# Attention and mixture of experts on one core: one block in place of four, stacks loaded earlier, router steps closer, 39 expert tiles

### Which function is being tuned?

```python
# x (32,128,128), ctx (32,128,96), 16 heads of 8, 8 experts of 128 -> 512 -> 128, top 2
def xattn(query, kv, ...):
    q = (query @ Wq + bq) ...; k = (kv @ Wk + bk) ...; v = (kv @ Wv + bv) ...
    attn = softmax(clip(einsum('bhqd,bhkd->bhqk', q, k) * D ** -0.5, -1e4, 1e4))
    attn = where(any(isnan(attn)), 1 / Nkv, attn)
    return einsum('bhqk,bhkd->bqhd', attn, v).reshape(B, Nq, Cq) @ Wo + bo
def ffn(x, ...):
    P = softmax(x @ Wg); mask = top-2 one-hot; P_norm = P * mask / (sum(P * mask) + 1e-9)
    h = gelu(einsum('bsd,edf->ebsf', x, W1) + b1)
    return einsum('ebsd,bse->bsd', einsum('ebsf,efd->ebsd', h, W2) + b2, P_norm)
x = x + tanh(g_xattn) * xattn(layernorm(x), ctx)
x = x + tanh(g_ffn)   * ffn(layernorm(x))
```

### What does the change do?

All engines run one program without a meeting point; buffers of the experts and of the final stage lie in tiles of the attention. Stacks are cleared whole, two pairs at the start by VectorE and GpSimd and two by GpSimd during the projections, and pairs 0 to 3 are loaded by the projections' SyncE pipeline. Context tiles have three buffers and are loaded two groups ahead. The router's steps follow the attention step sooner (layer norm at lag 2 in place of 6, scatter at 6 in place of 12), and the last group of four is made two groups of two. The padding stores are shared by two queues. The weights of the first two tiles are loaded before the last rows are scattered, and a small Gelu stands ahead of the experts. There are 39 tiles, and an answer's row is its position times 32 plus its sequence, so that four sequences of a position lie together.

```diff
-    NT = 2 * T // TP + E
+    NT = 2 * T // TP + E - 1
-    XB, TB, WB = 2, 8, 4
+    XB, CB, TB, WB = 2, 3, 8, 4
...
+        def clear_keys(e, i):
+            e.tensor_copy(kst[i][:, :, :].rearrange("p h n -> p (h n)").bitcast(F32),
+                          minus_col[:, 0:1].to_broadcast([P, H * S])).then_inc(filled[i], 1)
+        def clear_queries(e, i):
+            e.memset(qst[i][:, :, :].bitcast(F32), 0.0).then_inc(filled[i], 1)
...
+            def first_keys(b, k, g):
+                if b % 2 == 0 and b // 2 < 2:
+                    load_key_stack(sp, b // 2)
+                elif b in (4, 5):
+                    load_key_stack(sp, b - 2)
...
-            pipeline(sp, [(-1, load), (2, store_key), (1, store_value), (3, store_query)], NG, XB)
+            pipeline(sp, [(-2, load), (2, store_key), (1, store_value), (3, store_query),
+                          (6, store_bias), (5, first_keys), (5, first_queries)], NG, XB)
...
-            pipeline(v, [(1, norm), (2, key_parts), (0, stats), (3, query_parts)], NG, XB)
+            pipeline(v, [(0, stats), (3, query_parts), (2, key_parts), (0, norm),
+                         (4, bias_parts), (9, expert_bias_copy)], NG, XB)
...
-            pipeline(gp, [(2, key_third), (0, rstd), (3, query_third)], NG, XB)
+            pipeline(gp, [(0, rstd), (3, query_third), (2, key_third), (0, fill), (1, pad_rows)], NG, XB)
...
-        U_RSTD, U_X2, U_X2T, U_LG, U_POS, U_SCAT = 6, 7, 8, 9, 11, 12
+        SIZE = [GB] * (NG - 1) + [GB // 2] * 2
+        UPTO = [sum(SIZE[:g + 1]) for g in range(len(SIZE))]
+        U_RSTD, U_X2, U_X2T, U_LG, U_POS, U_SCAT = 2, 2, 3, 4, 5, 6
...
+            act.wait_ge(s_pex, NR)
+            act.activation(gelu_ready[:, :], eps[:, 0:1], ACT.Gelu)
...
-        with nc.Block() as block:
-            @block.sync
-            def _(sp):
-                attend_sync(sp)
-                sp.wait_ge(s_ends, 1)
-                for e in range(E):
...
+        def pad_ends(q, experts):
+            q.wait_ge(s_ends, 1)
+            for e in experts:
...
-                gp.iota(stage[i][:, :, :, ROW_C], [[S, GB], [T, 2]], base=(i - SG) * GT, channel_multiplier=1, **exact).then_inc(s_stage0, 1)
+                gp.iota(stage[i][:, :, :, ROW_C], [[1, GB], [T, 2]], base=(i - SG) * GB, channel_multiplier=B, **exact).then_inc(s_stage0, 1)
...
+            sp.wait_ge(s_table, 1)
+            sp.wait_ge(s_z, 2 * B)
+            weights(0)
+            weights(1)
+            sp.wait_ge(s_pad, 16 * E)
+            sp.wait_ge(s_idle, 16)
+            for i in range(SG):
+                sp.wait_ge(s_scat[i], scattered(NR - SG + (i - NR) % SG))
+            sp.wait_ge(s_table, 2)
+            for t in range(NT):
+                rows(t)
+                if t >= 2:
+                    weights(t)
...
-                        sp.dma_start(y12[k][:, n, :, :], answer[bass.ds(b * GT + n * T, GT), :].rearrange("(b s) d -> s b d", s=S)).then_inc(s_y12[k], 16)
+                    sp.dma_start(y12[k][:, n, :, :], answer[bass.ds(n * T, T), :].rearrange("(s b) d -> s b d", b=B)[:, bass.ds(b * GB, GB), :]).then_inc(s_y12[k], 16)
...
         with nc.Block() as block:
             @block.sync
             def _(sp):
+                project_sync(sp)
+                attend_sync(sp)
+                pad_ends(sp, range(0, E // 2))
+                experts_sync(sp)
+                answers_sync(sp)
```

More of the change, by code:

```diff
@@ L163, in build @@
         qk_in = [sem(f"qk_in{i}") for i in range(QKB)]
+        filled = [sem(f"filled{i}") for i in range(QKB)]
         def load_query_stack(sp, pair):
-            h = pair % QKB
+            h, g = pair % QKB, pair * 2 // GB
+            if pair < QKB:
+                sp.wait_ge(filled[h], 2)
+            sp.wait_ge(q_out[g % XB], 16 * (GB // 2) * (g // XB + 1))
             sp.dma_start(qst[h][0:QK_ROWS, :, :].rearrange("r h n -> r (h n)"),
@@ L193, in build @@
[L193 to L201, removed]
@@ L202, in build @@
-        bo_s = at("bo_s", [1, NP3, D], BF16)
+        wq_raw = sb("wq_raw", [P, D])
+        wk_raw = sb("wk_raw", [C + 1, D])
+        cin = [sb(f"cin{i}", [P, GB, C]) for i in range(CB)]
+        st1 = [sb(f"st1_{i}", [P, GB, 6]) for i in range(XB)]
+        mv1 = [sb(f"mv1_{i}", [P, GB, 2]) for i in range(XB)]
+        ve1 = [sb(f"ve1_{i}", [P, GB]) for i in range(XB)]
+        rs1 = [sb(f"rs1_{i}", [P, GB]) for i in range(XB)]
+        xn = [sb(f"xn{i}", [P, GB, D]) for i in range(XB)]
+        xnT = [sb(f"xnT{i}", [P, GT]) for i in range(XB)]
@@ new lines, in build @@
+        cT = [sb(f"cT{i}", [C + 1, GT]) for i in range(XB)]
+        qfull = [sb(f"qfull{i}", [P, GT]) for i in range(XB)]
+        rest = [[sb(f"rest{a}{i}", [P, GT]) for a in range(2)] for i in range(XB)]
+        parts = [[sb(f"parts{a}{i}", [P, NP3, GT], BF16) for a in range(2)] for i in range(XB)]
+        vp = [sb(f"vp{i}", [P, GB, H, VW]) for i in range(XB)]
+        nan_sum = sb("nan_sum", [P, 1])
+        b1raw = sb("b1raw", [E * FT, P])
+        bo_raw = sb("bo_raw", [1, D])
+        bo_rest = sb("bo_rest", [1, D])
@@ L216, in build @@
         s_split = sem("s_split")
-        s_bparts = sem("s_bparts")
         s_bst = sem("s_bst")
-        s_bld = sem("s_bld")
-        x_in = [sem(f"x_in{i}") for i in range(XB)]
+        x_in = [sem(f"x_in{i}") for i in range(CB)]
         s_stat = sem("s_stat")
@@ L611, in build @@
-        stage = [at(f"stage{i}", [P, GB, 2, QW]) for i in range(SG)]
-        KT = T // TP + 1
-        iota_k = at("iota_k", [1, KT])
-        iota_t = at("iota_t", [1, NT])
-        n_e = at("n_e", [1, E])
-        n_cmp = at("n_cmp", [1, E, KT])
-        tiles = at("tiles", [1, E])
-        gap = at("gap", [1, E])
-        t_end = at("t_end", [1, E])
-        ones_e = at("ones_e", [1, E])
-        passed = at("passed", [1, NT, E])
-        moved = at("moved", [1, NT, E])
-        moved_by = at("moved_by", [1, NT])
@@ new lines, in gates_scalar, with constants_vector @@
+        def gates_scalar(act):
+            act.wait_ge(s_late, 16 * len(late_loads))
+            act.activation(tg[:, :], gate[:, :], ACT.Tanh).then_inc(s_tg, 1)
+        def constants_vector(v):
+            v.memset(minus_col[:, :], 0.0).then_inc(s_vconst, 1)
+            v.wait_ge(s_vconst, 1)
+            v.memset(minus_col[M_ROW0:M_ROW0 + NP3, :], MINUS_ONES).then_inc(s_vconst, 1)
+            v.memset(zeros_b[:, :], 0.0).then_inc(s_vconst, 1)
+            v.memset(ones_b[:, :], 1.0).then_inc(s_vconst, 1)
+            for i in range(XB):
+                v.memset(cT[i][C:C + 1, :], 1.0).then_inc(s_vconst, 1)
+                v.memset(vp[i][:, :, :, DH:VW], 1.0).then_inc(s_vconst, 1)
+            clear_queries(v, 0)
+            v.wait_ge(s_vconst, 2)
+            clear_keys(v, 0)
+            v.wait_ge(s_const, N_FIRST)
+            v.tensor_copy(ident_b[:, :], ident[:, :]).then_inc(s_vconst, 1)
@@ new lines, in constants_tensor @@
+        def constants_tensor(pe):
+            pe.wait_ge(s_const, N_FIRST)
+            pe.wait_ge(s_vconst, N_VCONST)
+            pe.wait_ge(s_ordered, 3)
+            pe.wait_ge(s_load, SMALL)
+        vst = [sb(f"vst{i}", [P, 2, H * VW]) for i in range(2)]
+        mx = [sb(f"mx{i}", [P, H]) for i in range(2)]
+        mm = [sb(f"mm{i}", [P, NP3, H]) for i in range(2)]
+        mrow = [sb(f"mrow{i}", [NP3 * H, S], BF16) for i in range(2)]
+        zE = [sb(f"zE{i}", [P, H * S]) for i in range(2)]
@@ new lines, in build @@
+        oS = sb("oS", [P, BANK])
+        rsum = sb("rsum", [P, H])
+        on = sb("on", [P, D])
+        oT = sb("oT", [P, S])
+        st2 = [sb(f"st2_{i}", [P, 6]) for i in range(2)]
+        mv2 = [sb(f"mv2_{i}", [P, GB, 2]) for i in range(2)]
+        ve2 = sb("ve2", [P, GB])
+        rs2 = [sb(f"rs2_{i}", [P, GB]) for i in range(2)]
+        nm2 = [sb(f"nm2_{i}", [P, GB]) for i in range(2)]
+        x2T = sb("x2T", [P, GT])
+        lg = sb("lg", [P, GB, E])
+        lmax = sb("lmax", [P, GB])
@@ new lines, in build @@
+        dl = sb("dl", [P, GB, E])
+        pex = sb("pex", [P, GB, E])
+        diff = sb("diff", [P, GB, E, E])
+        earlier = sb("earlier", [P, GB, E, E])
+        above = sb("above", [P, GB, E, E])
+        standing = sb("standing", [P, GB, E])
+        onehot = sb("onehot", [P, GB, 2, E])
+        sel = sb("sel", [P, GB, E], BF16)
+        row12 = sb("row12", [P, GB, 2, E])
+        a12 = sb("a12", [P, GB, 2, E])
+        zsum = sb("zsum", [P, GB])
+        pm = sb("pm", [P, GB, 2])
+        ssum = sb("ssum", [P, GB])
@@ new lines, in build @@
+        den = sb("den", [P, GB])
+        rden = sb("rden", [P, GB])
+        slot = sb("slot", [P, GB, E])
+        s12 = sb("s12", [P, GB, 2])
+        idx = [sb(f"idx{i}", [P, GB, 2], U32) for i in range(SG)]
+        stage = [sb(f"stage{i}", [P, GB, 2, QW]) for i in range(SG)]
+        KT = T // TP + 1
+        iota_k = sb("iota_k", [1, KT])
+        iota_t = sb("iota_t", [1, NT])
+        n_e = sb("n_e", [1, E])
```

(144 more changed lines are left out.)

611 lines of the change are left out of this document (265 added, 346 removed).

### What does the profiler show before the change?

How to read it: one execution, slowest core, us unless ns; L and a number is a source line. 1 busy time by engine, 2 the same in 40 slices (tenths; PEclk the granted TensorE clock), 3 DMA queues, 4 the chain that set the end, 5 groups by cost and what they waited for, 6 DMA issues and landing times. The chain is left out here.

```text
span 537.7 us, 11446 instructions
## 1 busy us (share of the span) xinstructions
PE 369.2 (69%) x3759; PEld 308.3 (57%) x3761; DVE 307.6 (57%) x851; ACT 223.6 (42%) x422; POOL 261.7 (49%) x354
## 2 busy tenths in 40 slices
PE   1568702369889989889887310499999999998000
PEld 0335402256667767767665210399999999998000
DVE  7688677427788898888865450134343443433044
ACT  2354510045677676666676300154443444433000
POOL 3366521023534687776868674035445455455100
PEclk9998865559999999898898655599999999999555
DMA  5188566715453465454110123567767777762187
GB/s 145 44 251 237 163 196 170 185 55 142 118 137 108 134 158 139 134 146 135 53 47 21 41 78 94 162 202 207 219 207 212 221 206 210 221 209 78 35 236 213
DMA packets 91887, 80.27 MB, mean 149 GB/s; under 512 B 14930, under 2 KB 80950, under 8 KB 89526
## 3 DMA queue, kind: packets, MB, share of 16 engines
q1 hardware_dynamic: 79200, 50.58, 33.8%
q10 hardware_dynamic: 8022, 19.39, 12.9%
q0 software_dynamic: 4608, 9.58, 5.4%
HBM read 56.65 MB, written 22.87 MB: 148 GB/s over the span
## 5 line engine op out<-in xcount | busy, mean ns | idle before, releaser
L1389 POOL DMA_INDIRECT answer_rows<-y,dest x80 | 76.6, 957 | 92.5 <-issue 68.3
L1334 ACT ACTIVATE hidT<-sc,bias 128x256 f32<-128x256 f32 x160 | 64.6, 471 | 79.8 <-PE sc L1301 79.8
L1313 PEld LDWEIGHTS bank<-w2t,hidT 128*128 128x128 f32 x640 | 77.5, 192 | 2.1
L1313 PE MATMUL bank<-w2t,hidT 128*128 128x128 f32 x640 | 77.8, 275 | 0.0
L1301 PE MATMUL sc<-xT,w1t 128*128 128x256 f32 x320 | 77.0, 385 | 0.0
L941 DVE TENSOR_REDUCE mx<-sc 128x8 f32<-128x1024 f32 x64 | 75.1, 1214 | 1.1 <-PE sc L746 1.1
L910 ACT ACTIVATE zE<-sc,lift,alive 128x1024 f32<-128x1024 f32 x64 | 73.5, 1200 | 4.9 <-PE sc L759 4.8
L1120 POOL DMA_INDIRECT queue_rows<-stage,idx x64 | 63.1, 985 | 23.1 <-issue 23.1
L1147 POOL TENSOR_SCALAR zE<-zE 128x1024 f32<-128x1024 f32 x64 | 58.1, 909 | 29.7 <-ACT zE L910 28.3
L746 PE MATMUL sc<-kst,qst 96*128 96x128 bf16 x512 | 42.5, 233 | 29.4 <-DVE bank L1223 18.2
L1301 PEld LDWEIGHTS sc<-xT,w1t 128*128 128x128 f32 x320 | 58.8, 194 | 6.5
(11 more groups left out here) (154 smaller groups left out, 565.7 us busy)
## 6 DMA issues: line engine op xcount, KB each, us to landing
w1t<-in_L_ffn_W SPq DMA_DIRECT2D x40, 256.0 KB, 2.9
w2t<-in_L_ffn_W SPq DMA_DIRECT2D x40, 256.0 KB, 3.4
qst<-q_parts ACTq DMA_DIRECT2D x14, 576.0 KB
kst<-k_parts ACTq DMA_DIRECT2D x42, 192.0 KB
xt<-queue_rows SPq DMA_DIRECT2D x40, 132.0 KB, 2.3
y<-answer_rows SPq DMA_DIRECT2D x16, 256.0 KB, 3.9
k_parts<-parts SPq DMA_DIRECT2D x16, 192.0 KB, 2.6
q_parts<-parts SPq DMA_DIRECT2D x16, 192.0 KB, 2.5
```

Source lines behind the costliest of these rows:

```text
L1313: i = pe.matmul(y_ps[p][:, j * D:(j + 1) * D], hidT[p][:, f, j * P:(j + 1) * P], w2t[t % WB][:, f, :], start=(f == 0), stop=(f == FT - 1))
L1334: i = act.activation(hidT[p][:, f, :], h_ps[p][f // 2][:, (f % 2) * TP:(f % 2 + 1) * TP], ACT.Gelu, bias=bias[t % TB][:, f:f + 1])
L1389: gp.indirect_dma_start(out=answer, out_offset=bass.IndirectOffsetOnAxis(ap=dest[k][:, j:j + 1], axis=0), in_=y[k][:, j, :], in_offset=Non ...
```

### How fast was the old version?

| stretch of the span, us | what runs | PE busy, us | DVE busy, us | granted clock | DMA GB/s |
|---|---|---|---|---|---|
| 0 to 60 | projections | 32.44 | 46.41 | 0.97 | 175 |
| 60 to 90 | their end, first stack loads | 7.65 | 20.50 | 0.63 | 162 |
| 90 to 110 | first products, maxima under way | 8.48 | 9.83 | 0.50 | 167 |
| 120 to 200 | attention steps | 70.74 | 66.68 | 1.00 | 131 |
| 280 to 340 | last steps, last router groups | 18.43 | 21.86 | 0.64 | 56 |
| 400 to 500 | expert tiles | 95.38 | 38.81 | 0.99 | 189 |
| 500 to 510 | no tile left | 0.00 | 0.00 | 0.50 | 13, 12 |
| 515 to 538 | final additions | 0.00 | 9.50 | 0.50 | 228 |

### Faster or slower?

New time over old: 0.9533, so faster.

The changed kernel took 515.1 us (median of four, 511.39 to 517.88) against 539.8 us for the kernel before in the same rounds: a ratio of 0.9533 with a 95% interval of 0.9458 to 0.9607. It is faster, but by half of the 49.8 us that were forecast, and it lies above the range of 478 to 509 us. The profiled execution took 516.83 us, with a span of 514.8 us.

A forecast was written before the change was run, and what follows sets the result against it. TensorE was taken to set the pace between the seams, with the change acting on the seams, where it waits. 23 - 2 + 17 + 3.8 + 4 + 4 = 49.8 us takes 540.4 to about 491 us, range 478 to 509.

The forecast's parts named there:

- the attention steps keep their pace: Attention steps: no change in pace, though a router chain packed into fewer steps may cost 2 us.
- The rival: Packed router chain stalls in-order engines in all 32 attention steps, 1.8 us each: 58 us back, 549 us; slower, chance 0.03.
- Start to second product: Kernel start to second attention product: earlier statistics and stack loads bring it to 88 us from 110.87, 23 us less.
- the crowding by loads: In the projections: added stack loads crowd them, one reason the gain to the second product is no larger; no own size.
- Last router group: Last router group to first expert tile: only four scatters, about 5 us, follow the weights; first product 17 us earlier.
- Tiles: Expert tiles: 3.85 us each, so one tile fewer than 40 gives 3.8 us.
- Behind the last tile: From 500.15 to 508.51 us only landing and the block's end are left; 4 us of it counted as gone.
- Final stage: The final 29 us move data at 228 GB/s; with four rows together, 4 us less.

### Why was the prediction wrong?

**The main cause.** The forecast had the attention steps keep their pace, with 2 us for the router packed into fewer steps. That step failed: from the second product of sequence 0 to the last residual the kernel took 207.1 us in place of 190.0. These are 15 of the 27 us by which the profiled executions gained less (22.9 us) than the forecast 49.8. The change put GpSimd's reciprocal root of the second layer norm behind its two clamps of the exponentials and left VectorE's shift, which waits for the root, ahead of VectorE's own clamp. In every fourth step VectorE stood 1.6 to 2.0 us, and the clamp that TensorE's product with the values waits for stood behind it; those steps took 6.9 to 8.1 us in place of 5.2 to 5.4. With VectorE's shift moved behind the maxima of the next step, and the norm and router behind it one step later but as packed as they were, the kernel took 502.5 us in place of 515.1, and the stretch 190.6 us. With the root alone put behind the clamps, the kernel before took 554.7 us in place of 541.5. Both directions show about 13 us. With the root ahead of the clamps and the norm one step later the time stayed at 516.2 us, as GpSimd's clamps then waited behind the root. So in this packed order the trip has to stand ahead of neither clamp.

**The rival was named, with the wrong size.** The forecast gave as its way to a slower kernel that the packed router stalls the engines in every attention step, by 1.8 us each, 58 us in all. The mechanism is the right one, and the forecast gave it 0.03 and left it out of the sum. These steps grew by 1.6 to 2.9 us (the longest of them with some 3 us at half clock), but that is one step in four, and the kernel stays faster. That it is one in four could be read ahead of any run: the root runs once per group of four sequences, and in GpSimd's loop it moved from ahead of the two clamps to behind them.

**Start to second product: 14.6 us sooner, 23 forecast.** The statistics did begin 8.0 us sooner, at 8.09 us, and the first product came at 73.47 us in place of 89.75. But the end of the projections did not follow their start, which is what the 23 us needed. The parts are: statistics 8.0 us sooner; from them to VectorE's last subtraction of queries 65.2 us in place of 55.3; from there to the first product 0.2 us in place of 18.4, so that the wait for fills and the block's end is gone whole; from the first to the second product 22.8 us in place of 21.1. The 9.9 us that the projections grew by ate the early start. The forecast had named the crowding by loads, without a size of its own: with the stack loads behind the projections instead, their last subtraction came 2.4 us sooner (one run). With GpSimd's four fills moved to VectorE's start the normalisations went back from 1019 to 343 ns in the median, but the statistics began 4.8 us later and the last subtraction came only 1.3 us sooner (one run). What holds the rest is open. The loads earn their place all the same: with them behind the projections the second product came at 109.9 us in place of 96.3. The last wait for the row maxima was not shortened at all, 11.66 us after and 11.43 before. In both kernels stacks were being loaded then, with the DMA engines busy 64% (77 to 93.7 us) and 72% (94.8 to 108.2 us); that these loads make the wait was not tried.

**Last router group: 15.1 us sooner, 17 forecast, a near hit that is partly luck.** First expert product 29.1 us behind the last residual in place of 44.2. The forecast had four scatters, 5 us, behind the last weights; there were eight (eleven before), and from the weights at 313.95 us to the end of the scatters at 324.11 us it took 10.2 us (13.9 before). What made up for it is that the weights themselves came 10.6 us behind the last residual in place of 16.3, and that the rows were asked for 4.4 us after the last scatter in place of 8.4 (331.11 to 339.54); from there the first expert product took 4.0 us in place of 5.5. With the router put back as before, in the merged program, the way took 36.6 us: 7.5 us come from the sooner router, and the other 7.6 us of the 15.1 from the missing block end, the early weights and the split padding stores together, which no run took apart.

**Tiles: 3.2 us for 3.8 forecast.** 150.90 us for 39 tiles in place of 154.14 for 40 is 3.87 and 3.85 us each; the term holds.

**Behind the last tile: 6.9 us for 4 forecast.** From the end of the last scatter's issue to the first load it took 1.4 us in place of 8.4. SyncE's program waits for the landing of every answer scatter ahead of that load in the changed kernel too, so landing took 1.4 us at most. The other 7 us went with the block's end; the forecast took 4 of the 8.4 us as gone.

**Final stage: nothing for 4 forecast.** The queue of the loads has 2,304 packets in place of 8,448 (the whole stage 6,548 in place of 12,672), and the rate stayed at 210 GB/s. The failed step is that four rows together were to speed the loads: the median from issue to landing is 3.8 us in place of 3.9. The 228 GB/s of the forecast are those of the last 23 us alone. Two lines of the DMA view of that stage, of the kernel before and of the kernel after (30 us in 40 slices, GB/s of each), show bursts over 340 GB/s with gaps near 15 between them:

```profile
GB/s 0 0 119 329 315 260 264 95 15 68 229 346 336 309 339 346 126 42 139 345 346 314 343 343 226 18 130 320 344 319 333 344 275 16 251 98 0 250 100 0
```

```profile
GB/s 22 0 169 309 341 309 257 14 0 169 235 344 318 238 363 363 68 41 229 269 396 258 304 370 214 16 180 242 362 369 219 381 285 61 115 235 0 223 127 0
```

The loads of a group wait for the additions of the group two before, in both kernels, and the period of some 6 us for two groups is the same. That this wait of the two buffers sets the stage is read from the traces and was not tried.

### What carries over to other kernels?

When work of one engine order is moved, write down, for each operation that waits on another engine, what stands behind it in the same order and who waits for that; a wait of 1.6 to 2.0 us in front of a clamp that the matrix engine needs made the step 1.6 to 2.9 us longer each time here, though VectorE was busy 72% and GpSimd 67% of the time from 124 to 290 us. Putting the root ahead of the other engine's clamps moved the cost there; only the order in which neither clamp stood behind the trip got the time back. A stretch whose work is unchanged but reordered is not an unchanged stretch, and fills given to a less busy engine can lengthen the operations of its neighbour.

### What did the runs show of the hardware?

GpSimd's fills slow VectorE's work from SBUF to SBUF. The normalisation of one 128x128 tile took 1019 ns in the median and up to 2930 with GpSimd's fills among the projections, 343 ns with them on VectorE, and 339 ns before. The mean was 967, 706 and 468 ns, so some long ones remain without the fills. In the timeline of the kernel after, four normalisations take 3.51 us across a copy and a subtraction of GpSimd:

```profile
21.48 1.16 POOL L394 TENSOR_TENSOR parts<-rest,parts 128x512 bf16<-128x512 f32 x1
21.55 3.51 DVE L343 TENSOR_SCALAR xn<-x_res,mv,rs 128x128 f32<-128x128 f32 x4 [0.43 <-POOL rs L390]
22.58 1.89 POOL L247 COPY kst<-minus_col 128x2048 f32<-128x2048 f32 x1
```

The Trainium skill, "SBUF — State Buffer", section "Who interferes with whom", states that VectorE in a 2-port mode, which a tensor_scalar can enter, contends with GpSimd for a shared pair of ports, and that the second to come blocks until the first is done. The trace agrees in kind: 3.51 us in place of four times 0.34.

VectorE's shift of 128x4 values is longer beside GpSimd as well: 940 ns in the median before and 771 ns with the root ahead of the clamps, where GpSimd's clamps run beside it, and 164 ns in the changed kernel and in the kernel before with the root behind the clamps, where they are over.

The end of a block behind scatters of GpSimd was not free: 8.4 us from the last scatter's issue to the next load at both such ends before, 4.4 and 1.4 us in one block, where the same landings are waited for. At the first seam, where no scatters stand ahead, VectorE's last operation ends at 88.76 us and the next block's first operation, a fill on GpSimd, starts at 89.03.
